# First chunk's sources of two tiles by selection matmuls, and another order of work up to the first chunk

### Which function is being tuned?

```python
e = jnp.stack([tbl_0[ids[:, 0]], ..., tbl_38[ids[:, 38]]], axis=1)      # (1024, 39, 16)
x0 = h = e
for W in (W0, W1):                       # W0: (128, 39*39, 1), W1: (128, 39*128, 1)
    Wr = W[:, :, 0].reshape(128, 39, h.shape[1])
    h = jnp.einsum('bfd,bqd,hfq->bhd', x0, h, Wr)
    outs.append(h)
z = jnp.sum(jnp.concatenate(outs, axis=1), axis=2)                       # (1024, 256)
h = jnp.concatenate([z, dense_ctx], axis=1)                              # dense_ctx: (1024, 16)
h = jnp.maximum(h @ W_top1 + b_top1, 0.0)                                # 512
h = jnp.maximum(h @ W_top2 + b_top2, 0.0)                                # 256
y = h @ W_top3                                                           # 1
```

### Which lines change?

- Constant 0/1 matrices (`select_sb`) are loaded. For tiles 0 and 1 the sources of chunk 0 are four matmuls of `x_sb` with them, copied from PSUM by ScalarE. The sources of chunk 1 of these tiles come by 11 transfers on one queue; those of chunks 2 and 3, and all of the other tiles, come as before.
- Loads at the start are in another order and on two queues; the hot ids of a tile come in two transfers. The context's part of the first dense layer (`given`) is split, two quarters before and two after tile 0's lookups. Both tiles' lookups now stand ahead of tile 0's turns.
- ScalarE does all of the tripling and copying for tile 0. For tiles 0, 1 and 2 the rows are tripled in two parts, fields 0 to 32 and the last 6.
- The first chunk goes through layer 1 pair by pair over its four groups (`first_layer1`), into another PSUM tile.
- Tile 1's lots are turned at the end of tile 0's third chunk and in its fourth; tile 2's lots from the end of tile 1's third chunk through its fourth (before: in the second).

```diff
...
+SPLIT_TILES = 3
+LATE = 6
+SOON = F - LATE
...
-def build(nc, ids, hot_ids, ident, hot_tab8, hot_tab10, hot_numbers, tables, ctx_t, w0_ab, w0_ba, w1, own,
+def selections():
+
+    source = source_fields()
+    out = np.zeros((F, SOURCES, ROWS), np.float32)
+    for j in range(1, SOURCES + 1):
+        for row in range(ROWS):
+            if source[row, j] >= 0:
+                out[source[row, j], j - 1, row] = 1
+    return out
...
+        def soon_gathers(t):
+            return 16 * (SOON - (HOT_FIRST if t < HOT_EARLY else HOT))
...
-        def lot_slots(t, c):
-
-            return c == (2 if t == 0 else 1) and t + 1 < TILES
+        def lot_slot(t, c, slot):
+
+            if t + 1 < TILES:
+                if t == 1:
+                    return {(2, 3): 0, (3, 0): 1, (3, 1): 2, (3, 2): 3}.get((c, slot))
+                if t > 1 and c == 1:
+                    return slot
+            return None
...
+            def bring_second(t, j, g, shift):
+
+                cols = slice(CHUNK, 2 * CHUNK)
+                sp.dma_start(source_sb[F * g:F * (g + 1), 0, j - 1, cols], x_sb[t][shift:shift + F, cols])\
+                  .then_inc(source_loaded[0][0 if j == 1 else 1 if j < SOURCES else 2], 16)
+
+            def bring_seconds(t):
+                sp.wait_ge(turned_copied, LOTS * (t + 1))
+                if t >= 1:
+                    sp.wait_ge(multiplied, STEPS * (CHUNKS * (t - 1) + 2))
+                for j in range(1, SOURCES):
+                    for g in range(3):
+                        bring_second(t, j, g, SHIFTS[g][j])
+                for g in range(2):
+                    bring_second(t, SOURCES, g, LAST[g])
...
             def load_first_hot_ids(t):
-                sp.dma_start(first_near[t].rearrange("p f b -> p (f b)").bitcast(i32),
-                             hot_ids[t:t + 1, :].to_broadcast([128, HOT_FIRST * BT])).then_inc(hot_ids_loaded[t], 16)
+                for low, high, loaded in ((0, HOT, hot_ids_loaded[t]), (HOT, HOT_FIRST, first_ten_loaded[t])):
+                    sp.dma_start(first_near[t][:, low:high, :].rearrange("p f b -> p (f b)").bitcast(i32),
+                                 hot_ids[t:t + 1, BT * low:BT * high].to_broadcast([128, (high - low) * BT]))\
+                      .then_inc(loaded, 16)
...
             load_first_ids(0)
-            for to, of in ((ctx_sb, ctx_t), (wt1c_sb, w_top1c)):
-                sp.dma_start(to[:], of).then_inc(ctx_loaded, 16)
+            sp.dma_start(hot_numbers_sb[:, :], hot_numbers).then_inc(numbers_loaded, 16)
             load_first_hot_ids(0)
-            sp.dma_start(bt1_sb[:, :], b_top1).then_inc(ctx_loaded, 16)
-            sp.dma_start(hot_numbers_sb[:, :], hot_numbers).then_inc(numbers_loaded, 16)
-            sp.dma_start(hot_tab8_sb[:, :, :], hot_tab8).then_inc(hot_tab8_loaded, 16)
             load_first_ids(1)
-            sp.dma_start(hot_tab10_sb[:, :, :], hot_tab10).then_inc(hot_tab10_loaded, 16)
             load_first_hot_ids(1)
             sp.dma_start(ident_sb[:, :], ident).then_inc(ident_loaded, 16)
+            sp.dma_start(select_sb[:, :, :], select).then_inc(select_loaded, 16)
+            sp.dma_start(w0ab_sb, w0_ab).then_inc(w0_loaded, 16)
+            sp.dma_start(w0ba_sb, w0_ba).then_inc(w0_loaded, 16)
             sp.dma_start(ids_sb[:, HOT_EARLY:TILES, :], ids[HOT_EARLY:TILES].rearrange("t p f -> p t f"))\
               .then_inc(ids_loaded, 16)
-            sp.dma_start(w0ab_sb, w0_ab).then_inc(w0_loaded, 16)
-            sp.dma_start(w0ba_sb, w0_ba).then_inc(w0_loaded, 16)
-            sp.dma_start(own_sb[:, :], own).then_inc(w0_loaded, 16)
             sp.dma_start(w1_sb[:, :, :], w1).then_inc(w1_loaded, 16)
             for to, of in ((wt1z_sb, w_top1z), (wt2_sb, w_top2), (bt2_sb, b_top2), (wt3_sb, w_top3)):
                 sp.dma_start(to[:], of).then_inc(top_loaded, 16)
 
...
-            sp.wait_ge(turned_copied, LOTS)
-            for c in range(2):
-                for j in (1, 2):
-                    for g in range(3):
-                        bring_chunk(c, j, g, SHIFTS[g][j])
-            bring_sources(0, 1)
-            load_hot_ids(HOT_EARLY)
-            for t in range(1, TILES):
+            for t in range(TILES):
                 if HOT_EARLY < t + 1 < TILES:
                     load_hot_ids(t + 1)
-                bring_sources(t, 0)
+                if t < HOT_EARLY:
+                    bring_seconds(t)
+                else:
+                    bring_sources(t, 0)
                 bring_sources(t, 1)
+                if t == 0:
+                    load_hot_ids(HOT_EARLY)
...
             def copy_h1t(n):
                 act.wait_ge(h1t_ready, n + 1)
                 if n >= 2:
                     act.wait_ge(gram_ready, n - 1)
-                act.activation(h1t_sb[:, n % 2, :, :], h1t_ps[n % 2][:, :, :], ACT.Copy).then_inc(h1t_copied, 1)
+                of = h1t_ps[n % 2][:, :, :] if n >= 1 else gram_ps[:, :, 0:H]
+                act.activation(h1t_sb[:, n % 2, :, :], of, ACT.Copy).then_inc(h1t_copied, 1)
...
+            def triple_part(t, late):
+
+                if late:
+                    act.wait_ge(gathered[t % 2], gathers(t))
+                else:
+                    act.wait_ge(gathered_soon[t], soon_gathers(t))
+                    act.wait_ge(hot_summed, hot_count(t))
+                    if t >= 1:
+                        act.wait_ge(turned, LOTS * t)
+                low, high = (SOON, F) if late else (0, SOON)
+                once = rows_sb[t % 2][:, low:high, :].rearrange("p (g f) d -> p d g f", g=1)
+                act.activation(thrice_sb[:, :, :].rearrange("p d (g f) -> p d g f", g=3)[:, :, :, low:high],
+                               once.to_broadcast([BT, D, 3, high - low]), ACT.Copy).then_inc(rows_tripled, 1)
+
+            def copy_selected(t, j):
+
+                act.wait_ge(selected, SOURCES * t + j)
+                if t >= 1 and j == 1:
+                    act.wait_ge(multiplied, STEPS * (CHUNKS * (t - 1) + 1))
+                rows = ROWS if j < SOURCES else LAST_ROWS
+                act.activation(source_sb[0:rows, 0, j - 1, 0:CHUNK], selected_ps[t][j - 1][0:rows, :], ACT.Copy)\
+                   .then_inc(selected_copied, 1)
+
...
-            act.wait_ge(numbers_loaded, 16)
-            act.wait_ge(ctx_loaded, 16 * 3)
-            for t in range(HOT_EARLY):
-                for m in range(M1 // 128 // 2):
-                    for half in range(2):
-                        copy_given(M1 // 128 // 2 * t + m, half)
+            def measure_first(t):
                 act.wait_ge(hot_ids_loaded[t], 16)
                 measure(first_near[t], 0, HOT, 0)
+                act.wait_ge(first_ten_loaded[t], 16)
                 measure(first_near[t], HOT, HOT_FIRST, 1)
-            triple_rows(0, 0)
-            for lot in range(LOTS // 2):
+
+            act.dma_start(own_sb[:, :], own).then_inc(own_loaded, 16)
+            for to, of in ((ctx_sb, ctx_t), (wt1c_sb, w_top1c), (bt1_sb[:, :], b_top1)):
+                act.dma_start(to, of).then_inc(ctx_loaded, 16)
+            act.dma_start(hot_tab8_sb[:, :, :], hot_tab8).then_inc(hot_tab8_loaded, 16)
+            act.dma_start(hot_tab10_sb[:, :, :], hot_tab10).then_inc(hot_tab10_loaded, 16)
+            act.wait_ge(own_loaded, 16)
+            act.activation(spread[:, :, :, F:FO].rearrange("p g s o -> p g (s o)"),
+                           own_sb[:, :].rearrange("p (g s) -> p g s", g=1).to_broadcast([128, CHUNKS * GROUPS, 2]),
+                           ACT.Copy).then_inc(w0_ready, 1)
+            act.wait_ge(ctx_loaded, 16 * 3)
+            for m in range(M1 // 128 // 2):
+                copy_given(m)
+            act.wait_ge(numbers_loaded, 16)
+            for t in range(HOT_EARLY):
+                measure_first(t)
+            for m in range(M1 // 128 // 2, M1 // 128):
...
             for n in range(CHUNKS * TILES):
                 t, c = n // CHUNKS, n % CHUNKS
+                lots = [lot_slot(t, c, slot) for slot in range(LOTS)]
                 if c == 1 and t >= 1:
                     copy_z2(t - 1)
+                if n == 3:
+                    for lot in (2, 3):
+                        copy_lot(1, lot, second_turned_ps[lot])
                 if n >= 1:
                     copy_gram(n - 1)
-                if lot_slots(t, c):
-                    copy_lot(t + 1, 0, work_ps[:, :])
+                if n == 2:
+                    triple_part(1, True)
+                if n == 3:
+                    for j in range(1, SOURCES + 1):
+                        copy_selected(1, j)
+                if lots[0] is not None:
+                    copy_lot(t + 1, lots[0], work_ps[:, :])
                 if t >= 1:
                     if c == 0:
...
+                if t == 1 and c == 2:
+                    triple_part(t + 1, False)
+                    triple_part(t + 1, True)
+                for slot in (1, 2):
+                    if lots[slot] is not None:
```

(205 more changed lines are left out.)

### Where does the old version spend its time?

The page is one execution under the profiler, slowest core; times in us unless marked ns, Lnnn a source line. Parts: engine busy times, 40 slices in busy tenths (PEclk is TensorE's granted clock), DMA queues, the critical chain, the costliest instruction groups (busy, mean ns, idle before and its releaser), DMA issues.

```text
span 454.5 us, 9573 instructions
## 1 busy us (share of the span) xinstructions
PE 421.1 (93%) x4192; PEld 399.3 (88%) x4192; DVE 201.1 (44%) x280; ACT 136.8 (30%) x179; POOL 230.4 (51%) x220
## 2 busy tenths in 40 slices
PE   2967499959999999999999999999999999999988
PEld 1367398949999999999999999999999999999977
DVE  0176857146335642376046804472356424632200
ACT  0622005402433133323233414324331332202321
POOL 6777778777777777787778677730000000000000
PEclk9996779978999999999999999999999999999999
DMA  6940662364226420662056303631163006500000
GB/s 228 390 150 7 154 162 71 79 169 88 62 42 160 128 65 8 160 164 66 9 116 167 106 7 81 173 87 47 37 173 104 1 2 166 147 1 1 1 1 0
DMA packets 20840, 42.99 MB, mean 95 GB/s; under 512 B 7968, under 2 KB 11552, under 8 KB 20414
## 3 DMA queue, kind: packets, MB, share of 16 engines
q1 hardware_dynamic: 13366, 39.79, 30.7%
q0 software_dynamic: 6912, 1.78, 4.0%
q10 hardware_dynamic: 520, 0.80, 0.6%
HBM read 14.23 MB, written 0.00 MB: 31 GB/s over the span
## 4 chain that ended last, share of the span: by engine, by line
PE 85%; SPq 2%; DMA 2%; DVE 1%; ACT 1%; issue 1%
PE h1t_ps L614 45%; PE top_ps L638 15%; PE gram_ps L628 7%; PE work_ps L711 3%; PE work_ps L692 3%; PE top_ps L655 3%; PE work_ps L703 2%; DMA source_sb<-x_sb 2%; SPq L218 2%; PE top_ps L647 1%; PE top_ps L648 1%; SPq L226 1%; PE top_ps L662 1%; DVE prods L470 1%; PE h1t_ps L678 0%
## 5 line engine op out<-in xcount | busy, mean ns | idle before, releaser
L285 POOL DMA_INDIRECT rows_sb<-tbl,ids_sb x216 | 230.2, 1066 | 70.2 <-issue 65.2
L614 PE MATMUL h1t_ps<-w_sb,prods 117*128 117x128 f32 (+1 forms) x1792 | 225.2, 282 | 12.1 <-DVE prods L470 12.1
L614 PEld LDWEIGHTS h1t_ps<-w_sb,prods 117*128 117x128 f32 (+1 forms) x1792 | 213.1, 196 | 16.3 <-DVE prods L470 7.7
L470 DVE TENSOR_TENSOR prods<-source_sb,x_sb 117x512 f32<-117x512 f32 x64 | 58.9, 956 | 54.0 <-PE h1t_ps L614 38.7
L638 PE MATMUL top_ps<-gram,w_sb 128*128 128x128 f32 x624 | 71.1, 276 | 1.4 <-ACT gram L323 1.4
L638 PEld LDWEIGHTS top_ps<-gram,w_sb 128*128 128x128 f32 x624 | 70.3, 192 | 1.5 <-ACT gram L323 1.5
L470 DVE TENSOR_TENSOR prods<-source_sb 117x1024 f32<-117x1024 f32 x64 | 58.3, 953 | 0.0
L323 ACT ACTIVATE gram<-gram_ps 128x1280 f32<-128x1280 f32 x32 | 39.6, 1236 | 62.1 <-PE gram_ps L628 62.1
L312 ACT ACTIVATE h1t_sb<-h1t_ps 128x512 f32<-128x512 f32 x32 | 19.1, 597 | 120.2 <-PE h1t_ps L614 117.1
L628 PE MATMUL gram_ps<-spread,h1t_sb 32*128 32x80 f32 x1024 | 37.2, 283 | 0.7 <-ACT h1t_sb L312 0.7
L493 DVE TENSOR_TENSOR m_sb<-top_ps,given_m 128x512 f32<-128x512 f32 x7 | 4.8, 691 | 72.7 <-PE top_ps L648 72.7
(11 more groups left out here) (65 smaller groups left out, 226.4 us busy)
## 6 DMA issues: line engine op xcount, KB each, us to landing
source_sb<-x_sb SPq DMA_DIRECT2D x165, 156.0 KB
hot_near<-hot_ids SPq DMA_DIRECT2D x6, 640.0 KB, 4.2
rows_sb<-tbl,ids_sb POOLq DMA_INDIRECT x216
w_sb<-w SPq DMA_DIRECT2D x1, 2496.0 KB, 14.2
prods<-hot_ids SPq DMA_DIRECT2D x2, 1152.0 KB, 10.8
source_sb<-x_sb SPq DMA_DIRECT2D x12, 78.0 KB
source_sb<-x_sb ACTq DMA_DIRECT2D x10, 78.0 KB
hot_tab_sb<-hot_tab SPq DMA_DIRECT2D x1, 644.0 KB, 8.1
```

What stands on the lines that cost most here:

```text
L285: pool.indirect_dma_start(rows_sb[t % 2][:, f, :], None, tables[f], bass.IndirectOffsetOnAxis(ap=ids_sb[:, t, f:f + 1], axis=0)).then_inc( ...
L470: dve.tensor_tensor(to[0:ROWS, k:k + many, :], part[0:ROWS, low:low + many, :], one.to_broadcast([ROWS, many, CHUNK]), ALU.mult).then_inc( ...
L614: last = pe.matmul(h1t_ps[n % 2][:, g, :], at, w0_sb[0:rows_of(k), k, :], start=(k == 0), stop=(k == NP - 1))
```

### How long did it take before?

| Engine | busy us | share of the span | instructions |
|---|---|---|---|
| TensorE matmul (PE) | 421.1 | 93% | 4192 |
| TensorE weight load (PEld) | 399.3 | 88% | 4192 |
| VectorE (DVE) | 201.1 | 44% | 280 |
| ScalarE (ACT) | 136.8 | 30% | 179 |
| GpSimd (POOL) | 230.4 | 51% | 220 |

### What was expected?

TensorE was taken to bound the kernel once its pipeline runs. 12 + 10.5 - 3.4 - 16, about 3 to 5 us off 461.5, led to a forecast of 457.3 us, range 449 to 465.

### Faster or slower?

The edit cost 0.69% of the run time.

The kernel after took 464.33 us (median of 20 runs, 459.91 to 466.62) against 461.4 us before (20 runs): a ratio of 1.0069, 95% interval 1.0045 to 1.0094. It is slightly slower. Its profiled execution took 461.83 us, with a span of 460.0 us. The profiled execution of the kernel before (456.27 us) was quicker than any of its 20 timed ones (457.77 to 464.50), so the two traces lie further apart (5.5 us of span) than the two medians (2.9 us).

The account below looks back on a forecast made before the run.

Parts of the forecast that it names:

- 12 us at the front: Program opening up to chunk 0's products: earlier picks, less copying and no source transfers save 12 us, between 8 and 16.
- 10.5 - 3.4 us at tile 1: Tile 1's start: selection removes a 5.6 us gap and slow clock, about 10.5 us, and adds 3.4 us of matmuls.
- 16 us given back at tile 2: Before chunk 8: later lots make a new gap of 11 to 12 us, plus 4 to 5 us of slow clock.
- VectorE's first pick: In the opening: moved context loads and later context matmuls bring this pick some 7 us before its 25.06 us.
- the slow stretch after the old gap: Tile 1, behind its 5.6 us source gap: 14 records took 3.28 us instead of 1.56; about 5 us in all.
- The prediction's own way to a loss: Opening stays at low clock, front yields only 5 us, tile 2 gives back 17; ends near 466 us.
- The rival by which the rows of tile 2 come too late for an earlier turn: Tile 1's chunk 5: gathered rows come after about 105 us, TensorE waits 8 us or more; 452 to 460 us.
- The prediction's step from durations to a hidden transfer: Before chunk 8: 12.65 us from first issue to product, only 1.56 us to hide it, so a gap of 11 to 12.

### Why was the prediction wrong?

The main cause of the outcome is where the change turns tile 2's lots. With these lots put back into tile 1's second chunk, and nothing else of the change but their tripling touched, the kernel took 445.5 us, against 464.3 us as changed and 461.3 us before. The rest of the change is worth 15.8 us; this placement takes 18.8 us back. Put alone into the kernel before, it cost 18.35 us (479.65 us). Turned that late, the lots leave TensorE almost nothing to do while tile 2's sources are on their way: it idles for 11.4 us before tile 2's first chunk, and the records behind that run at the low clock.

The prediction named this mechanism and both gains, and forecast a small gain: 457.3 us, from 12 us at the front, 10.5 - 3.4 us at tile 1 and 16 us given back at tile 2. (These terms give 458.4 us; the stated forecast is 1.1 us below their sum.) The mechanism was right; the sizes of two terms, the front and the price of the new gap, were not. The gains were forecast at 19.1 us and measured at 15.8 (461.3 - 445.5); the loss was forecast at 16 and measured at 18.8. Some 3 us on each side turned the sign of a difference of 3 to 5. The forecast itself gave a gain of over 1% a chance of 0.45 only.

- **12 us off the front: too much; 10.3 us by medians**, with the kernel that kept the new opening and took the other parts back (450.97 us, four executions; the interval of its ratio, 5.5 to 12.4 us, does not exclude 12). In the traces TensorE's `turn_x` in tile 0's third chunk comes 5.7 to 10.4 us earlier, never 12. The step that failed was VectorE's first pick "some 7 us" earlier. It came 4.9 us earlier (20.20 against 25.06 us). The context's matmuls still began at 7.88 us (8.93 before), and the half of them left in front took 7.19 us, so ScalarE was free for the first ids only at 15.69 us. The products of chunk 0 began 10.2 us earlier (44.33 against 54.50 us), but 1.6 us of that were gone at `turn_x` (66.83 against 75.44).
- **7.1 us at tile 1: about right.** From that `turn_x` to the second layer of tile 0 took 36.46 us before and 29.81 after, 6.65 less. By medians it is 5.5 us (451.0 - 445.5, four executions each), which is too loose to tell from 7.1. The 10.5 us of gap and slow clock did go, and with them a wait of 0.90 us before the lots. But the four selection matmuls took 3.8 us, not 3.4, and the products behind them came late: 28 records from 84.03 us took 3.98 us instead of 3.12, while VectorE worked on sources that ScalarE had just copied. 10.5 + 0.9 - 3.8 - 0.9 = 6.7 us.
- **16 us given back at tile 2: too little; 18.8 us by medians (464.3 - 445.5), 19.2 us in the trace.** The gap itself was right: 6.30 + 5.12 = 11.4 us idle, where 11 to 12 were forecast. The step that failed was the price of what surrounds it. Missing were 1.1 us in which TensorE waited for the tripling, now close ahead of the lots, and the length of the slow stretch. It was sized by the slow stretch after the old gap (about 5 us). Here it also took in the first lookup (1.71 us instead of 0.89) and the group behind it (2.02 instead of 1.56), and two records inside the gap, 6.7 us in all. 11.4 + 1.1 + 6.7 = 19.2. The size taken was also one case among several: from the gap's end to the second layer 14.81 us passed at tile 1 in the trace that the prediction read, which was of a quick execution (456.27 us, the median being 461.4). The same instructions took 16.75 us there in the trace of the kernel with only tile 2's lots moved. At tile 2 of the kernel after it was 15.90 us.

The prediction's own way to a loss had the front yield only 5 us and tile 2 give back 17, to end near 466 us. The time came close to that, but the division did not: by medians the front kept about 10 us, and tile 2 gave back 18.8.

The rival by which the rows of tile 2 come too late for an earlier turn is refuted: with the lots in the second chunk their last rows were tripled by 104.7 us, and the first lot needed them at 110.4 us.

The prediction's step from durations to a hidden transfer was sound. One matmul group of 1.56 us stood between the last lot and the chunk that needed its sources, against 13.7 us from the end of that lot (134.45) to the product on TensorE (148.19). With the lots one chunk earlier, so that a whole chunk stood in between, the kernel took 457.3 us; with two chunks in between, 445.5 us and no gap.

The Trainium skill (DMA: Bandwidth & Descriptors, section "Issuing engines are not separate DMA queues") says that the time a sequencer takes to initiate a DMA is usually small beside the DMA itself. For one transfer the trace agrees: an issue took 0.74 to 0.78 us (one of them 1.65), against 4.52 us from the last issue to its arrival. But nine issues in a row on one queue took 7.2 us (135.10 to 142.32), more than that arrival.

### What carries over to other kernels?

When work that starts a transfer is moved, measure in the trace the whole path from its last instruction to the first that uses the data, and count the work left between them; here 13.7 us of path met 1.6 us of cover. Price a gap of TensorE with the slow records behind it: moving the lots one chunk earlier cut the idle time from 11.4 to 5.1 us and won 7 of 19 us; about 2.5 of the rest belonged to another wait in that run, and the others came only with the removal of the gap. When a forecast is a small difference of large terms, each known to 2 or 3 us, its sign is open, and a change of several parts is better split: with one part left out this change took 15.8 us off, and with it the kernel was 2.9 us slower. And one trace is one execution: before a term is sized by it, compare its time with the median.

### What did the runs show of the hardware?

The granted clock was not the same in every execution of the same instructions. Over the 20 executions of the kernel after its mean lay between 0.952 and 0.967, and the span between 458.1 and 464.8 us; the two shortest spans (458.1 and 458.7) had 0.966 and 0.967. Two traces show where such time goes. The kernel before, and the same kernel with only tile 2's lots moved, have the same instructions up to the second layer of tile 0; the first came there at 111.90 us, the second at 115.88. Behind the same gap before tile 1, the first lookup and the group after it, in the one and in the other:

```profile
106.33 1.27 PE L711 MATMUL work_ps<-hot_tab_sb,hot_near 125*128 125x128 f32 x8
107.43 1.73 PE L614 MATMUL h1t_ps<-w_sb,prods 117*128 117x128 f32 x14
```

```profile
109.01 1.91 PE L717 MATMUL work_ps<-hot_tab_sb,hot_near 125*128 125x128 f32 x8
110.71 2.42 PE L620 MATMUL h1t_ps<-w_sb,prods 117*128 117x128 f32 x14
```

At the very end of the kernel after, in its profile, the last second layer took longer than before. Both kernels have the same two short waits ahead of it. TensorE's timeline and the stretch from 444 to 448 us (length; PE, PEld, DVE, ACT, POOL busy us; granted clock; DMA share; GB/s), of the kernel before and of the kernel after:

```profile
438.76 8.98 PE L638 MATMUL top_ps<-gram,w_sb 128*128 128x128 f32 x78 [1.36 <-ACT gram L323]
...
444.00:448.00 4.00, 4.00 (x38) 4.00 (x37) 0.00 (x0) 0.23 (x1) 0.00 (x0) 1.00 0.00 0
```

```profile
442.68 10.60 PE L729 MATMUL top_ps<-gram,w_sb 128*128 128x128 f32 x78 [1.36 <-ACT gram L354]
...
444.00:448.00 4.00, 4.00 (x26) 4.00 (x25) 0.00 (x0) 0.00 (x0) 0.00 (x0) 0.64 0.01 4
```

From 444 to 448 us the clock was 0.64 in the kernel after and 1.00 in the kernel before. That is 1.6 us of the 5.5 us between the two profiled spans; the other 3.9 us lie between the starts of this layer. In the traces of the four kernels made from the two it took 8.97 us once and 10.51 to 11.93 us three times, each time behind the same wait of 1.36 us. Why the clock fell in some and not in others was not tried.

In the slow stretches a group of 14 records took 3.28 us (from 154.34 us of the kernel after, at a granted clock of 0.50, after TensorE had waited 6.30 and 5.12 us) and otherwise 1.56 (from 162.25 us, at 1.00), a factor of 2.1. The Trainium skill (TensorE: Matmul & The Clock Gate, section "What's actually happening") says that the array runs either at 1.2 or at 2.4 GHz. These two paces agree with it, and a mean such as the 0.63 of the stretch from 148.20 to 164.20 us is then a mixture of both.
